# Eight-core Perceiver layer: low weight halves moved from GpSimd to VectorE, and similarities ahead of position entries

## The chip, the cores and the metric

The kernel runs on one Trainium2 chip as one program on 8 cores; each core computes one of the 8 batch elements and no core talks to another. The metric is the device time in microseconds (us) of the slowest core.

## The reference

For every batch element, x is 64 tokens of width 256, the context 1601 rows of width 256. Three sub-layers follow each other, each added to x:

```python
x = x + xattn(layernorm(x), ctx)     # 3 rounds of slot attention with a GRU
x = x + attn(layernorm(x))           # 16 heads of 64, with position entries ("cope")
x = x + ffn(layernorm(x))            # 8 experts, the 2 best are weighed in

def cope(q, sim, pos_emb):           # sim = q k^T * scale, 64 x 64 per head
    P = minimum(reverse_cumsum(sigmoid(sim)), 63)
    E = q @ pos_emb                  # one entry per position
    w = P - floor(P)
    return w * E[ceil(P)] + (1 - w) * E[floor(P)]
# attention: softmax(sim + cope) @ v, then @ Wout + b_out
```

## The kernel before, in words

Every engine has its own instruction list, written by hand; semaphores (`wait_ge`, `then_inc`) are the only order between engines, and each engine works through its list in the order of the code. So an instruction that waits holds everything behind it on its engine.

**Rounds.** `for s in range(ITERS)` runs three rounds (s = 0, 1, 2; "rounds two and three" are s = 1 and 2). In each, TensorE (PE) makes scores, ScalarE (ACT) takes exponentials, VectorE (DVE) normalises them in `softmax(s)`, PE sums the update U over the 13 row groups of the context in `update(s)` (L813), and DVE divides it in `take_update` (rden L1248, upd L1249). PE turns upd (L859), ACT takes its high 16-bit half u16 (L557), DVE the low half in `low_update` (L1253), PE makes the gates, ACT takes the tanh of them, and `new_state` on DVE ends the round: g1 L1259, cand L1260, keep L1262, zh L1263, mix L1265, the new state h32 L1266.

**Weight halves.** The query and key weights of the second sub-layer, `aqk32` (2 weights x C = 2 row halves, four chunks k of 128x1024 f32), are needed as a high and a low float16 half, `aqk16`. ACT scales each chunk (`scale_weights`, L481) and rounds it (`high_weights`, L487, which raises `aw_hi`). GpSimd (POOL) subtracts in `low_weights(k)` (L360, raises `aw_lo`): chunks 0 and 1 in round two, chunks 2 and 3 in round three, after the last `a_done` of the round. PE waits for four `aw_lo` before the projections, and so does SyncE (SP) before it loads expert 4 over `aqk32`.

**Attention.** After a norm (`ln_...(1)`), PE projects queries and keys for heads in two halves g = 0, 1 (`project`, 96 matmuls on L656). ACT copies the queries (L572), DVE the keys (`kT`, L1333). `sims(g)` (L894) makes 8 similarity matmuls into bank 4+g (`SIM[g]`, with kT moving) and 8 position-entry matmuls into bank 6+g (`EP[g]`, with pos_tab moving), all 64x64 and f32. They stand in turn, a similarity matmul on one row half r of the array and an entry matmul on the other. One semaphore, `sim_full`, tells of both. ACT then makes gates from SIM (`half_gates`, L577) and copies EP twice (`both_tables`, L580 and L581). DVE turns gates into positions (L1388 to L1383) and picks entries in five steps (L1417, ACT copying in `move`, L594, between them); `neighbours(g)` (L1436, L1438) makes the two interpolation parts. PE meanwhile makes values (L907), then runs matmuls on zeros whose result nobody reads (`idle`, L663), which keep it active, then REST (L918, L919, after ACT's `even_cast` L602), more idle matmuls, and the six adds into the scores (L925): two entries, then up and down part of each half. `largest(g)` (L1443) on DVE starts the softmax of the heads.

A f32 matmul leaves two records in the trace, so 32 matmuls of `sims` are 64 records.

Of the kernel before, what the change touches and what calls it, by code (L numbers as in the profile page):

```python
# [19 lines left out]
ALU = mybir.AluOpType  # L20
# [19 lines left out]
def perceiver_program(nc, d, shapes):  # L40

    N, D, M, H, DH, E, F = shapes
    C = D // P
# [12 lines left out]
    with ExitStack() as ctx:  # L56
# [119 lines left out]
        def over(words, dt=F32):  # L176
# [56 lines left out]
            h_turned x1b_done x_split_hi x_split_lo xT32_done q_proj k_proj v_proj q_taken k_taken v_taken  # L233
            sim_full gate_tanh gate_made pads_made tab_made moved picked up_done down_part cope_added
            logit_done p_exp p_done aT_full aT_done
# [10 lines left out]
         h_turned, x1b_done, x_split_hi, x_split_lo, xT32_done, q_proj, k_proj, v_proj, q_taken, k_taken,  # L246
         v_taken, sim_full, gate_tanh, gate_made, pads_made, tab_made, moved, picked, up_done, down_part, cope_added,
         logit_done, p_exp, p_done, aT_full,
# [50 lines left out]
        def _(sp):  # L299
# [17 lines left out]
            for e in range(E):  # L317
                if e == 0:

                    sp.wait_ge(h_ready, ITERS + 1)  # L320
                elif e == LATE:

                    sp.wait_ge(aw_lo, 2 * C)
                elif e == LATE + 3:

                    sp.wait_ge(k_proj, 2)
                sp.dma_start(gu_of(e), d["gu"][e]).then_inc(in_ex[e], 16)
                sp.dma_start(dn_of(e), d["dn"][e]).then_inc(in_ex[e], 16)
# [6 lines left out]
        def _(pool):  # L335
# [14 lines left out]
            def ln_scale(n):  # L350
# [3 lines left out]
                                   ALU.pow).then_inc(ln_r_done, 1)  # L354

            def low_weights(k):

                w, c = divmod(k, C)
                pool.wait_ge(aw_hi, k + 1)
                pool.tensor_tensor(aqk16[:, w, 1, c], aqk32[:, w, c], aqk16[:, w, 0, c],  # L360
                                   ALU.subtract).then_inc(aw_lo, 1)

# [41 lines left out]
            for s in range(ITERS):  # L404
# [5 lines left out]
                if s == 0:  # L410
                    row_norms(0)
                    row_norms(1)
                    row_table(0)
                    row_norms(2)
                    pool.wait_ge(A_lo, C)
                    for gate in SPLIT_ORDER:
                        scaled_state_weights(gate)
                    for gate in SPLIT_ORDER:
                        low_state_weights(gate)
                else:  # L420
                    row_table(s)

                    pool.wait_ge(a_done, 4 * s + 4)
                    for k in range((s - 1) * C, s * C):
                        low_weights(k)
            ln_scale(1)
# [5 lines left out]
        def _(act):  # L432
# [145 lines left out]

            def both_tables(g):
                act.activation(tab[:, 0, hv[g], 0:N], EP[g], ACT.Copy)  # L580
                act.activation(tab[:, 1, hv[g], 0:N], EP[g], ACT.Copy).then_inc(tab_made, 1)  # L581

            half_gates(0)
            both_tables(0)
            half_gates(1)
            act.wait_ge(gate_tanh, 2)
            act.activation(gate[:, hv[1]], gate[:, hv[1]], ACT.Copy, bias=-0.5, scale=0.5).then_inc(gate_made, 1)
            both_tables(1)

# [61 lines left out]
        def _(pe):  # L651
# [224 lines left out]
            pe.wait_ge(x_split_lo, 1)  # L876
            pe.wait_ge(aw_lo, 2 * C)

            def project(w, out, g, done):
# [3 lines left out]
                last.then_inc(done, 1)  # L883

            def sims(g):

                pe.wait_ge(q_taken, g + 1)
                pe.wait_ge(k_taken, g + 1)
                for r0 in range(2):
                    for i in range(HT4):  # L890
                        t = g * HT4 + i
                        for out, r, mov in ((SIM[g], r0, kT[:, t]), (EP[g], 1 - r0, pos_tab[:])):
                            rows = slice(r * DH, (r + 1) * DH)
                            last = pe.matmul(out[rows, i], qT[rows, t], mov[rows], start=(i == 0), stop=(i == HT4 - 1))  # L894
                last.then_inc(sim_full, 1)

            for g in range(2):
                project(0, QP, g, q_proj)
                project(1, KP, g, k_proj)
            pe.wait_ge(in_pos, 16)  # L900
            sims(0)
            pe.wait_ge(xT32_done, 1)
            pe.wait_ge(in_av, 16)
# [6 lines left out]

            sims(1)
            values(0)
            values(C - 1).then_inc(v_proj, 1)

            idle(3, 22)

# [3 lines left out]
            idle(3, 2)  # L920
            pe.wait_ge(picked, 8)
            idle(3, 3)

# [120 lines left out]
        def _(dve):  # L1044
# [78 lines left out]
            def state_scale_start(s):  # L1123
                dve.wait_ge(ms_full, s + 1)
                dve.tensor_scalar(hms[0:N], HMS, 1e-6, None, ALU.add).then_inc(ms_read, 1)

            def low_query(s):
                dve.wait_ge(q_hi, s + 1)
# [158 lines left out]
            for s in range(ITERS):  # L1287
# [10 lines left out]
                if s == 0:  # L1298
# [12 lines left out]
                    shift_down(s)  # L1311
                softmax(s)
                take_update(s)
                if s == 0:
                    low_ih(1, 0)
                    low_ih(1, 1)
                low_update(s)
                new_state(s)

# [6 lines left out]
            ln_variance(1)  # L1326
            ln_normal(1, x1[:])
            dve.wait_ge(x_split_hi, 1)
            dve.tensor_tensor(xT16[:, 1], T, xT16[:, 0], ALU.subtract).then_inc(x_split_lo, 1)
# [247 lines left out]
```

## Time and profile before

| | before |
|---|---|
| three runs, us | 122.14, 131.14, 131.32 |
| median, us | 131.14 |
| the profiled execution, us | 121.85 |
| its span on the slowest core (core 4), us | 119.5 |
| spans of the 8 cores, us | 118.5 to 119.5 |
| PE busy | 107.7 us, 90% of the span |
| DVE busy | 71.2 us, 60% |
| ACT busy | 55.4 us, 46% |
| POOL busy | 28.0 us, 23% |

The span is the time from the first to the last instruction; the 2.35 us between it and the execution's own time lie around it. Busy shares are averages over the whole span, and PE's contains the idle matmuls. In a row of the timeline stand start, duration, engine, line, operation, what is written and read, shapes, the count, and in brackets how long the engine sat idle ahead of it and who released it. A DVE or ACT row's duration runs to the write's end; the next instruction may begin a little before that.

### The profile page before, as it was taken

The page shows a single profiled execution, that of the slowest core. Times are in us where ns is not written, and L with a number is a line of the kernel's source. Part 1 is how long each engine was busy: PE and PEld are TensorE (multiplying, and loading weights), DVE is VectorE, ACT ScalarE, POOL GpSimd, SP SyncE. Part 2 cuts the span into 40 slices and gives each one's busy share as a digit, 9 for nine tenths or more (in the row PEclk, how much of TensorE's full clock was granted, in tenths as well). Part 3 has the DMA queues.
Part 4 walks back from the last instruction along what each step waited for, and adds up shares of the span by engine and source line. Part 5 has one row for each costly group of instructions (what it writes and reads, how often), then busy time and mean ns, then how long its engine had stood idle before and what let it go on. Part 6 is the DMA issues. An engine that isn't in the chain of part 4 may idle for free.

```text
span 119.5 us, 3272 instructions; the slowest of 8 cores (118.5 to 119.5 us)
## 1 busy us (share of the span) xinstructions
PE 107.7 (90%) x1316; PEld 69.3 (58%) x1316; DVE 71.2 (60%) x248; ACT 55.4 (46%) x173; POOL 28.0 (23%) x36
## 2 busy tenths in 40 slices
PE   5978989988896998969989998999899999999992
PEld 2556857667496854957634953456373335555581
DVE  5289597895559646595473369995533673323210
ACT  4017999991379933699500271722410123131320
POOL 4052087996030291304901000000001000000000
PEclk9999999999999999999999999999999999999999
DMA  3999999997000000000029999999999995000000
GB/s 60 227 289 258 347 374 335 313 304 312 8 5 0 5 0 0 5 0 5 0 58 396 336 271 307 339 333 299 347 322 354 335 339 195 1 0 5 3 0 22
DMA packets 4925, 21.24 MB, mean 178 GB/s; under 512 B 941, under 2 KB 1455, under 8 KB 3503
## 3 DMA queue, kind: packets, MB, share of 16 engines
q1 hardware_dynamic: 4623, 20.77, 53.6%
q10 hardware_dynamic: 288, 0.27, 0.7%
q8 instruction: 10, 0.16, 0.6%
q14 instruction: 4, 0.03, 0.1%
HBM read 20.97 MB, written 0.07 MB: 176 GB/s over the span
## 4 chain that ended last, share of the span: by engine, by line
PE 40%; issue 27%; DVE 19%; ACT 7%; POOL 5%; POOLq 1%; DVEq 0%
PE bank L1000 12%; PE bank L656 6%; PE bank L1019 6%; PE bank L663 6%; PE bank L813 4%; ACT aqk L445 2%; PE bank L1009 2%; POOL arena L392 2%; DVE e L1149 2%; DVE mx L1155 1%; DVE e L1202 1%; ACT e L495 1%; POOL A L385 1%; DVE arena L1279 1%; PE bank L747 1%
## 5 line engine op out<-in xcount | busy, mean ns | idle before, releaser
L663 PE MATMUL bank<-idle 128*128 128x512 f16 x103 | 27.7, 402 | 2.1 <-DVE idle L1082 1.2
L663 PEld LDWEIGHTS bank<-idle 128*128 128x128 f16 x103 | 10.1, 106 | 13.7 <-issue 4.9
L813 PE MATMUL bank<-arena,e 128*64 128x129 f32 x156 | 9.9, 276 | 2.2 <-DVE e L1202 2.2
L495 ACT ACTIVATE e<-e,shift,rinv 128x64 f32<-128x64 f32 x27 | 11.5, 429 | 0.4 <-DVE shift L1162 0.4
L360 POOL TENSOR_TENSOR aqk<-aqk 128x1024 f16<-128x1024 f32 x4 | 8.4, 2132 | 11.6 <-ACT aqk L487 5.9
L813 PEld LDWEIGHTS bank<-arena,e 128*64 128x64 f32 x156 | 8.5, 135 | 3.5 <-DVE e L1202 3.2
L353 POOL TENSOR_TENSOR ln_r<-ln_var,minus_half 128x1 f32<-128x1 f32 x3 | 1.7, 566 | 35.0 <-DVE ln_var L1063 35.0
L640 ACT ACTIVATE arena<-bank 128x256 f32<-128x256 f32 x8 | 3.1, 384 | 12.7 <-PE bank L1000 12.7
L1491 DVE SCALAR_TENSOR_TENSOR arena<-arena,bank 128x256 f32<-128x256 f32 x8 | 3.4, 420 | 9.0 <-ACT arena L640 9.0
L656 PE MATMUL bank<-q,arena 128*128 128x64 f16 x234 | 8.0, 193 | 0.7 <-DVE arena L1279 0.6
L656 PEld LDWEIGHTS bank<-q,arena 128*128 128x128 f16 x234 | 7.4, 98 | 1.8 <-DVE arena L1279 1.2
L656 PE MATMUL bank<-h,arena 128*128 128x64 f16 x144 | 6.4, 193 | 1.2 <-DVE h L1269 0.9
L1000 PE MATMUL bank<-gu_early,arena 128*64 128x512 f32 x32 | 7.3, 597 | 0.0
L656 PEld LDWEIGHTS bank<-h,arena 128*128 128x128 f16 x144 | 5.5, 98 | 2.6 <-DVE h L1269 1.9
L704 PE MATMUL bank<-arena 128*128 128x512 f32 (+1 forms) x16 | 5.6, 491 | 0.0
L495 ACT ACTIVATION_READ_ACCUMULATOR e<-e,shift,rinv 128x1 f32 x27 | 5.1, 189 | 0.0
L1019 PEld LDWEIGHTS bank<-dn_early,arena 128*64 128x64 f32 x64 | 3.8, 137 | 2.3 <-issue 2.3
L1279 DVE TENSOR_TENSOR arena<-bank,arena 128x512 f16<-128x512 f32 (+1 forms) x7 | 4.4, 646 | 1.2 <-ACT arena L440 1.2
L1508 DVE SCALAR_TENSOR_TENSOR arena<-arena,bank 128x256 f32<-128x256 f32 x8 | 3.8, 481 | 1.6 <-PE bank L1009 1.4
L1202 DVE TENSOR_TENSOR e<-e,rw 128x256 f32<-128x256 f32 (+2 forms) x12 | 4.5, 375 | 0.4
L633 ACT ACTIVATE arena<-bank 128x512 f32<-128x512 f32 (+1 forms) x5 | 2.6, 512 | 4.2 <-PE bank L1009 4.2
L445 ACT ACTIVATE aqk<-arena 128x256 f16<-128x256 f32 x11 | 4.4, 409 | 0.0
(203 smaller groups left out, 214.4 us busy)
## 6 DMA issues: line engine op xcount, KB each, us to landing
gu_early<-in_gu SPq DMA_DIRECT2D x4, 1024.0 KB, 11.6
aqk<-in_aqk SPq DMA_DIRECT2D x1, 2048.0 KB, 19.5
dn_early<-in_dn SPq DMA_DIRECT2D x4, 512.0 KB, 13.6
aqk<-in_gu SPq DMA_DIRECT2D x2, 1024.0 KB, 24.0
arena<-in_gu SPq DMA_DIRECT2D x2, 1024.0 KB, 26.1
arena<-in_ctx_main SPq DMA_DIRECT2D x3, 516.0 KB, 7.8
av<-in_av SPq DMA_DIRECT2D x1, 1024.0 KB, 21.4
wo<-in_wo SPq DMA_DIRECT2D x1, 1024.0 KB, 20.2
```

The costliest lines, as they stand in the source:

```text
L360: pool.tensor_tensor(aqk16[:, w, 1, c], aqk32[:, w, c], aqk16[:, w, 0, c], ALU.subtract).then_inc(aw_lo, 1)
L445: ins = act.activation(junk[:, t].rearrange("p (c n) -> p c n", c=C), X[:, t, :, 0:P], ACT.Square, accum_out=ms[:, t:t + 1])
L495: ins = act.activation(e32[:, t], e32[:, t], ACT.Exp, scale=rinv[:, t:t + 1], bias=shift[:, t:t + 1], accum_out=sm[:, t:t + 1])
L656: ins = pe.matmul(out, stat(a, c), mov(b, c), start=(first and i == 0), stop=(last and i == len(todo) - 1))
L663: pe.matmul(bank[:, b, :], idle16[:, 0:P], idle16[:], start=True, stop=True)
L704: last = pe.matmul(FOLD[e][part], wv[:, o, e * P:(e + 1) * P], wihT[:, o, g0:g1], start=(o == 0), stop=(o == C - 1))
L813: last = pe.matmul(U[c * N:(c + 1) * N], e32[:, t], X[:, t, c], start=(t == 0), stop=(t == MT - 1))
L1000: last = pe.matmul(UP[e % UPS][h * N:(h + 1) * N], x3T[:, c * N:(c + 1) * N], gu_of(e)[:, c, h].rearrange("p g n -> p (g n)"), start=(c == 0),
L1019: last = pe.matmul(OUT[c * N:(c + 1) * N], hidT[:, e % 4, j, h * N:(h + 1) * N], dn_of(e)[:, f, c], start=(e == 0 and f == 0), stop=(e == ...
L1202: dve.tensor_tensor(e32[:, t0:t1], e32[:, t0:t1], bc(rw[:, t0:t1]), ALU.mult).then_inc(a_done, 1)
L1279: dve.tensor_tensor(XT16[:, 1, :, t0 * P:t1 * P], XTP[g], XT16[:, 0, :, t0 * P:t1 * P], ALU.subtract).then_inc(XT_lo, 1)
L1508: dve.scalar_tensor_tensor(hid[:, k], sg[:, k], share[:, e:e + 1], UP[e % UPS][:, FH:2 * FH], ALU.mult, ALU.mult).then_inc(hid_done, 1)
```

## The change

GpSimd's `low_weights` is gone, and with it its wait for `a_done`. VectorE gets a `low_weights(k, n0, n1)` with the same subtraction over columns n0 to n1. It is called at five places: after `softmax(s)` in rounds two and three (a whole chunk of 1024 columns), between `take_update` and `low_update` in round two (512), between `low_update` and `new_state` in rounds two and three (512), and in the attention's norm after `ln_normal(1)` (the last 512). `aw_lo` now counts to 6. On PE all similarity matmuls come first (`sims(0)`, `sims(1)`), then the entries of both halves (`entries`, own semaphore `ep_full`); within each, the two row halves r stand in turn and write one and the same bank. ACT makes both halves' gates before the tables. Of the idle matmuls, 3 ahead of REST and 3 behind it go, with the wait for `picked` between them.

```diff
...
@@ -320,7 +320,7 @@
                     sp.wait_ge(h_ready, ITERS + 1)
                 elif e == LATE:
 
-                    sp.wait_ge(aw_lo, 2 * C)
+                    sp.wait_ge(aw_lo, 3 * C)
                 elif e == LATE + 3:
 
                     sp.wait_ge(k_proj, 2)
...
@@ -352,13 +352,6 @@
                 pool.wait_ge(ln_var_done, n + 1)
                 pool.tensor_tensor(ln_r[:, n:n + 1], ln_var[:, n:n + 1], minus_half[:, 0:1],
                                    ALU.pow).then_inc(ln_r_done, 1)
-
-            def low_weights(k):
-
-                w, c = divmod(k, C)
-                pool.wait_ge(aw_hi, k + 1)
-                pool.tensor_tensor(aqk16[:, w, 1, c], aqk32[:, w, c], aqk16[:, w, 0, c],
-                                   ALU.subtract).then_inc(aw_lo, 1)
 
             def row_norms(k):
 
...
@@ -419,10 +412,6 @@
                         low_state_weights(gate)
                 else:
                     row_table(s)
-
-                    pool.wait_ge(a_done, 4 * s + 4)
-                    for k in range((s - 1) * C, s * C):
-                        low_weights(k)
             ln_scale(1)
 
             ln_scale(2)
...
@@ -577,14 +566,15 @@
                 act.activation(gate[:, hv[g]], SIM[g], ACT.Tanh, scale=0.5).then_inc(gate_tanh, 1)
 
             def both_tables(g):
+                act.wait_ge(ep_full, g + 1)
                 act.activation(tab[:, 0, hv[g], 0:N], EP[g], ACT.Copy)
                 act.activation(tab[:, 1, hv[g], 0:N], EP[g], ACT.Copy).then_inc(tab_made, 1)
 
             half_gates(0)
-            both_tables(0)
             half_gates(1)
             act.wait_ge(gate_tanh, 2)
             act.activation(gate[:, hv[1]], gate[:, hv[1]], ACT.Copy, bias=-0.5, scale=0.5).then_inc(gate_made, 1)
+            both_tables(0)
             both_tables(1)
 
             def move(g, i):
...
@@ -874,7 +864,7 @@
             idle(0, 3)
             pe.wait_ge(x_split_hi, 1)
             pe.wait_ge(x_split_lo, 1)
-            pe.wait_ge(aw_lo, 2 * C)
+            pe.wait_ge(aw_lo, 3 * C)
 
             def project(w, out, g, done):
                 for i, t in enumerate(range(g * HT4, (g + 1) * HT4)):
...
@@ -882,23 +872,31 @@
                                  lambda b, c: xT16[:, b, c * N:(c + 1) * N], i == 0, i == HT4 - 1)
                 last.then_inc(done, 1)
 
+            def head_products(g, out, mov_of):
+
+                for i in range(HT4):
+                    t = g * HT4 + i
+                    for r in range(2):
+                        rows = slice(r * DH, (r + 1) * DH)
+                        last = pe.matmul(out[rows, i], qT[rows, t], mov_of(t)[rows], start=(i == 0),
+                                         stop=(i == HT4 - 1))
+                return last
+
             def sims(g):
-
                 pe.wait_ge(q_taken, g + 1)
                 pe.wait_ge(k_taken, g + 1)
-                for r0 in range(2):
-                    for i in range(HT4):
-                        t = g * HT4 + i
-                        for out, r, mov in ((SIM[g], r0, kT[:, t]), (EP[g], 1 - r0, pos_tab[:])):
-                            rows = slice(r * DH, (r + 1) * DH)
-                            last = pe.matmul(out[rows, i], qT[rows, t], mov[rows], start=(i == 0), stop=(i == HT4 - 1))
-                last.then_inc(sim_full, 1)
+                head_products(g, SIM[g], lambda t: kT[:, t]).then_inc(sim_full, 1)
+
+            def entries(g):
+                pe.wait_ge(in_pos, 16)
+                head_products(g, EP[g], lambda t: pos_tab[:]).then_inc(ep_full, 1)
 
             for g in range(2):
                 project(0, QP, g, q_proj)
                 project(1, KP, g, k_proj)
-            pe.wait_ge(in_pos, 16)
             sims(0)
+            sims(1)
+            entries(0)
             pe.wait_ge(xT32_done, 1)
             pe.wait_ge(in_av, 16)
 
...
@@ -908,18 +906,16 @@
                                      stop=(c == C - 1))
                 return last
 
-            sims(1)
+            entries(1)
             values(0)
             values(C - 1).then_inc(v_proj, 1)
 
-            idle(3, 22)
+            idle(3, 19)
 
             pe.wait_ge(even_cast, 1)
             pe.matmul(REST, ident, pos, start=True, stop=False)
             pe.matmul(REST, ident, fr, start=False, stop=True).then_inc(rest_made, 1)
             idle(3, 2)
-            pe.wait_ge(picked, 8)
-            idle(3, 3)
 
             def into_scores(g, part, last=False):
                 return pe.matmul(SIM[g].rearrange("p t n -> p (t n)"), ident, part, start=False, stop=last,
...
@@ -1123,6 +1119,13 @@
             def state_scale_start(s):
                 dve.wait_ge(ms_full, s + 1)
                 dve.tensor_scalar(hms[0:N], HMS, 1e-6, None, ALU.add).then_inc(ms_read, 1)
+
+            def low_weights(k, n0, n1):
+
+                w, c = divmod(k, C)
+                dve.wait_ge(aw_hi, k + 1)
+                dve.tensor_tensor(aqk16[:, w, 1, c, n0:n1], aqk32[:, w, c, n0:n1], aqk16[:, w, 0, c, n0:n1],
+                                  ALU.subtract).then_inc(aw_lo, 1)
 
             def low_query(s):
                 dve.wait_ge(q_hi, s + 1)
...
@@ -1310,11 +1313,18 @@
                     peak(s, 1)
                     shift_down(s)
                 softmax(s)
+                if s:
+                    low_weights(C * (s - 1), 0, H * DH)
                 take_update(s)
                 if s == 0:
                     low_ih(1, 0)
                     low_ih(1, 1)
+                elif s == 1:
+                    low_weights(C * s - 1, 0, H * DH // 2)
                 low_update(s)
+                if s:
+                    half = H * DH // 2
+                    low_weights(C * s - 1, half * (2 - s), half * (3 - s))
                 new_state(s)
 
 
...
@@ -1325,6 +1335,7 @@
             dve.tensor_tensor(x1b[:], x1[:], bo[:], ALU.add).then_inc(x1b_done, 1)
             ln_variance(1)
             ln_normal(1, x1[:])
+            low_weights(2 * C - 1, H * DH // 2, H * DH)
             dve.wait_ge(x_split_hi, 1)
             dve.tensor_tensor(xT16[:, 1], T, xT16[:, 0], ALU.subtract).then_inc(x_split_lo, 1)
             dve.tensor_copy(xT32, T).then_inc(xT32_done, 1)
```

The order on DVE in round two, from the end of the softmax to the new state, before (`aqk` is aqk16 and aqk32, `e` e32, `bank` PSUM):

```order
L1202 TENSOR_TENSOR e<-e,rw 128x128
L1248 RECIPROCAL rden<-bank 128x1
L1249 TENSOR_SCALAR upd<-bank,rden 128x128
L1253 TENSOR_TENSOR u<-bank,u 128x128
L1259 SCALAR_TENSOR_TENSOR g<-rz,bank 128x128
L1260 SCALAR_TENSOR_TENSOR cand<-g,bank 128x128
```

and the same stretch of the changed kernel:

```order
L1205 TENSOR_TENSOR e<-e,rw 128x128
L1127 TENSOR_TENSOR aqk<-aqk 128x1024
L1251 RECIPROCAL rden<-bank 128x1
L1252 TENSOR_SCALAR upd<-bank,rden 128x128
L1127 TENSOR_TENSOR aqk<-aqk 128x512
L1256 TENSOR_TENSOR u<-bank,u 128x128
L1127 TENSOR_TENSOR aqk<-aqk 128x512
L1262 SCALAR_TENSOR_TENSOR g<-rz,bank 128x128
```

Three subtractions stand between instructions of the round that were neighbours. In round three the second of them is missing.

The order on PE from the projections to the six adds, before (`kT` moving is a similarity, `pos_tab` moving an entry; 32 rows on L894 in this alternation):

```order
L656 MATMUL bank<-arena,aqk 128x64 x96
L894 MATMUL bank<-kT,arena 64x64
L894 MATMUL bank<-pos_tab,arena 64x64
...
L907 MATMUL bank<-av,arena 64x512 x4
L663 MATMUL bank<-idle 128x512 x22
L918 MATMUL bank<-arena,const 128x512
L919 MATMUL bank<-arena,const 128x512
L663 MATMUL bank<-idle 128x512 x5
L925 MATMUL bank<-arena,const 128x256 x6
```

and in the changed kernel:

```order
L646 MATMUL bank<-arena,aqk 128x64 x96
L881 MATMUL bank<-kT,arena 64x64 x16
L881 MATMUL bank<-pos_tab,arena 64x64 x16
L905 MATMUL bank<-av,arena 64x512 x4
L653 MATMUL bank<-idle 128x512 x19
L916 MATMUL bank<-arena,const 128x512
L917 MATMUL bank<-arena,const 128x512
L653 MATMUL bank<-idle 128x512 x2
L921 MATMUL bank<-arena,const 128x256 x6
```

The 32 small matmuls are the same in number, sorted by what they make; 6 of the 27 idle matmuls are gone.

## Rows read from the trace of the kernel before

**Rows 1.** The page's second part: 40 slices of 2.99 us, tenths of busy time

```profile
PEclk9999999999999999999999999999999999999999
DMA  3999999997000000000029999999999995000000
```

**Rows 2.** Timeline, VectorE in round two, around the waits for other engines

```profile
40.57 0.29 DVE L1202 TENSOR_TENSOR e<-e,rw 128x128 f32<-128x128 f32 x1
41.89 0.17 DVE L1248 RECIPROCAL rden<-bank 128x1 f32<-128x1 f32 x1 [1.02 <-PE bank L813]
...
43.18 0.29 DVE L1253 TENSOR_TENSOR u<-bank,u 128x128 f16<-128x128 f32 x1 [0.73 <-ACT u L557]
44.27 0.29 DVE L1259 SCALAR_TENSOR_TENSOR g<-rz,bank 128x128 f32<-128x128 f32 x1 [0.80 <-PE bank L656]
```

**Rows 3.** Timeline, VectorE in round one: the widest subtraction into float16

```profile
13.74 0.69 DVE L1279 TENSOR_TENSOR arena<-bank,arena 128x512 f16<-128x512 f32 x1 [1.20 <-ACT arena L440]
```

**Rows 4.** Timeline, round three: ScalarE's rounding, and who waits for the update

```profile
54.35 1.04 ACT L487 ACTIVATE aqk<-aqk 128x1024 f16<-128x1024 f32 x1
...
56.33 0.17 DVE L1248 RECIPROCAL rden<-bank 128x1 f32<-128x1 f32 x1 [1.02 <-PE bank L813]
```

**Rows 5.** Line L1262 (keep) over the three rounds: ns min/median/max, first and last start

```profile
L1262 DVE TENSOR_SCALAR keep<-rz x3: 227/387/523, 30.6 to 59.3; 128x128 f32<-128x128 f32 x3
```

**Rows 6.** Timeline, rounds two and three: GpSimd's subtractions beside keep and zh

```profile
44.86 0.39 DVE L1262 TENSOR_SCALAR keep<-rz 128x128 f32<-128x128 f32 x1
44.91 0.31 ACT L565 ACTIVATE new<-cand 128x128 f32<-128x128 f32 x1
45.17 0.28 DVE L1263 SCALAR_TENSOR_TENSOR zh<-rz,h 128x128 f32<-128x128 f32 x1
...
57.62 2.13 POOL L360 TENSOR_TENSOR aqk<-aqk 128x1024 f16<-128x1024 f32 x1
...
59.31 0.52 DVE L1262 TENSOR_SCALAR keep<-rz 128x128 f32<-128x128 f32 x1
59.36 0.31 ACT L565 ACTIVATE new<-cand 128x128 f32<-128x128 f32 x1
59.76 0.28 DVE L1263 SCALAR_TENSOR_TENSOR zh<-rz,h 128x128 f32<-128x128 f32 x1
```

**Rows 7.** Timeline, VectorE after the attention's norm

```profile
64.73 0.29 DVE L1329 TENSOR_TENSOR arena<-bank,arena 128x128 f16<-128x128 f32 x1 [0.73 <-ACT arena L569]
```

**Rows 8.** Timeline, TensorE from the first similarity to the six adds

```profile
68.01 0.27 PE L894 MATMUL bank<-kT,arena 64*64 64x64 f32 x1
68.02 0.27 PE L894 MATMUL bank<-pos_tab,arena 64*64 64x64 f32 x1
...
70.03 1.94 PE L907 MATMUL bank<-av,arena 128*64 128x512 f32 x8
...
73.87 3.61 PE L663 MATMUL bank<-idle 128*128 128x512 f16 x16 [0.51 <-issue]
77.32 1.02 PE L918 MATMUL bank<-arena,const 128*128 128x512 f32 x2
...
79.03 1.24 PE L663 MATMUL bank<-idle 128*128 128x512 f16 x5
80.11 2.75 PE L925 MATMUL bank<-arena,const 128*128 128x256 f32 x12
```

**Rows 9.** Timeline, VectorE and ScalarE in the same stretch

```profile
68.12 0.42 DVE L1333 TENSOR_SCALAR kT<-bank 128x256 f32<-128x256 f32 x1 [0.91 <-PE bank L656]
...
69.73 0.29 DVE L1388 TENSOR_SCALAR arena<-arena 128x256 f32<-128x256 f32 x1 [1.19 <-ACT arena L577]
...
75.52 0.61 ACT L602 ACTIVATE arena<-arena 128x512 f32<-128x512 int16 x1
...
78.41 0.78 DVE L1417 COPY_PREDICATED arena<-arena 128x252 f32<-128x252 int16 x2 [0.20 <-ACT arena L594]
...
79.75 0.42 DVE L1436 SCALAR_TENSOR_TENSOR arena<-bank,arena 128x256 f32<-128x256 f32 x1
...
82.11 0.42 DVE L1443 TENSOR_REDUCE arena<-bank 128x4 f32<-128x256 f32 x1 [0.95 <-PE bank L925]
```

More of the change, by code:

```diff
@@ L233, in perceiver_program @@
             h_turned x1b_done x_split_hi x_split_lo xT32_done q_proj k_proj v_proj q_taken k_taken v_taken
-            sim_full gate_tanh gate_made pads_made tab_made moved picked up_done down_part cope_added
+            sim_full ep_full gate_tanh gate_made pads_made tab_made moved picked up_done down_part cope_added
             logit_done p_exp p_done aT_full aT_done
@@ L246, in perceiver_program @@
          h_turned, x1b_done, x_split_hi, x_split_lo, xT32_done, q_proj, k_proj, v_proj, q_taken, k_taken,
-         v_taken, sim_full, gate_tanh, gate_made, pads_made, tab_made, moved, picked, up_done, down_part, cope_added,
+         v_taken, sim_full, ep_full, gate_tanh, gate_made, pads_made, tab_made, moved, picked, up_done, down_part, cope_added,
          logit_done, p_exp, p_done, aT_full,
```

## The prediction

> **What bounds the kernel now.** I first read the page's slices [rows 1]: TensorE has its full granted clock (2.4 GHz) in all 40 of them, and the transfers end in slice 34, before 34 x 2.99 = 101.6 us. So the second load of weights is in some 18 us ahead of the end, and a core that reaches its experts a little sooner finds the data. The kernel is a chain of short steps between engines, and what counts is what each waits for. So I went on to the timeline of each engine, in the three places that the change touches.
>
> In a round, VectorE has three waits between the softmax and the new state [rows 2]: about 1.02 us for the update's last matmul, 0.73 us for ScalarE's half of it, 0.80 us for the gates. The norm of the attention has another of 0.73 us [rows 7]. After each of them VectorE is the next link of the chain, so work put there is free only up to its length.
>
> In the attention two chains run side by side. VectorE goes from the gates (69.73) through the picks to the neighbour parts (79.75) almost without a wait [rows 9]. TensorE goes through 64 records of small matmuls, values, idle matmuls, REST, five more idle matmuls and the six adds [rows 8]. They meet in `largest`, which VectorE starts at 82.11 after 0.95 us of waiting for the adds [rows 9]. Look at who is late: the first up part exists at 79.75 + 0.42 = 80.17, but TensorE starts its six adds only at 80.11, and the two entries come first. Twelve records lie between 80.11 and the end of the stream near 82.70, so an add is about 0.43 us, and the first up part is taken at 80.11 + 0.86 = 80.97, 0.8 us after it was ready. The picks were done at 78.41 + 0.78 = 79.19. So TensorE's own idle matmuls hold the attention up, not VectorE.
>
> **The change, part by part.** Sums are made against the profiled execution, 121.85 us. The three runs shown are 122.14, 131.14 and 131.32; it lies 0.2% under the lowest and 7% under the median. I forecast for executions of that kind; one of the longer kind would be longer by the same share.
>
> *The size of a piece.* No row shows a subtraction of 1024 columns on VectorE. The nearest is 0.69 us for 512 columns into float16 [rows 3]; the last softmax step, 128 columns, takes 0.29 [rows 2]. The slope is 0.40 / 384 = 1.04 ns a column, so 1024 columns take 1.22. The next instruction begins about 0.07 before an end (59.31 + 0.52 = 59.83 against zh at 59.76) [rows 6]. From above the piece is bounded by GpSimd's own 2.13 us [rows 6], from below by nothing under this slope; I take 1.22, as it is the same engine and kind.
>
> *Round two.* The softmax ends at 40.57 + 0.29 = 40.86 [rows 2]; the piece runs from 40.79 to 42.01, and rden can start at 41.94 instead of 41.89: +0.05. The two pieces of 512 (0.69) fit into 0.73 and 0.80 [rows 2]: 0.
>
> *Round three.* Here the first piece waits for ScalarE's rounding, which ends at 54.35 + 1.04 = 55.39 [rows 4]. So it runs from about 55.42 to 56.64, and rden starts at 56.57 instead of 56.33: +0.24. Queued behind it stand rden and upd, and TensorE's turn waits for those. The 512 piece is hidden as above. In the norm, the last piece (0.69) lies in a wait of 0.73 for ScalarE [rows 7]: 0. If it came out longer, the projections would start later by the excess, since TensorE waits for `aw_lo` and the split alike; SyncE, which also waits for it, has four experts' transfers ahead in the queue.
>
> *What GpSimd gives back.* `keep` takes 0.23 us in round one, 0.39 and 0.52 in rounds two and three [rows 5]; in the latter GpSimd's subtraction lies beside it and ends at 57.62 + 2.13 = 59.75, `keep` at 59.83 [rows 6]. So `keep` is held until GpSimd is done. With 0.23 in all rounds zh starts 0.15 sooner in round two and 0.29 in round three. ScalarE's candidate, the other input of the next step, is there at 44.91 + 0.31 = 45.22 and at 59.67, ahead of zh's new ends (45.30 and 59.75) [rows 6]. So both count: -0.44. Rounds together: 0.29 - 0.44 = -0.15.
>
> *Similarities first.* The 64 records run in pairs, one on each row half of the array, 0.01 us apart; 32 pairs take 70.03 - 68.01 = 2.02, or 0.063 a pair [rows 8]. If two similarity matmuls pair as well as a similarity and an entry do, `sims(0)` is 8 pairs instead of 16: gates come 0.50 sooner. `sims(1)` needs kT at 68.12 + 0.42 = 68.54 [rows 9], ready for TensorE near 68.59, while it is free at 68.51: TensorE loses 0.08. VectorE's chain moves by the 0.50: the first up part is there at 80.17 - 0.50 = 79.67, for TensorE near 79.72. ScalarE copies the tables later than before, but the first pick comes five microseconds after the gates.
>
> *Six idle matmuls fewer.* Five take 80.11 - 79.03 = 1.08, so 0.216 each [rows 8], six 1.30. REST would start at 77.32 - 0.65 + 0.08 = 76.75; its input, ScalarE's cast, is there at 75.52 + 0.61 - 0.50 = 75.63 [rows 9], so TensorE doesn't wait. The adds start at 80.11 - 1.30 + 0.08 = 78.89 (picks done at 79.19 - 0.50 = 78.69), and the first up part is taken at 78.89 + 0.86 = 79.75, just after it is there (79.72). Before it was 80.97: -1.22. The other three adds follow without a gap, and all behind them shifts with them. The removed wait for `picked` cost nothing, since the idle matmuls behind it already ran later.
>
> **Sum:** 121.85 - 1.22 - 0.15 = 120.48, so 120.5 us, 1.1% less.
>
> **The rivals.**
>
> *One bank, no pairs (slower than before).* Today the two records of a pair write different banks; in the changed kernel both row halves write the same one, and no row here shows such a pair. If they can't run together, 64 records take 64 x 0.063 = 4.04 instead of 2.02. `sims(0)` then ends when it does today, so the gates gain nothing, and TensorE is later by 2.02 - 1.30 = 0.72: 121.85 + 0.72 - 0.15 = 122.4. It ends slower than before once the small matmuls lose over 1.30 + 0.15 = 1.45 us. For it speaks that every pair in the rows has two banks; against it, that the two write different partitions. The Trainium skill (TensorEngine Tiling (Array Packing), Restrictions and Gotchas) says that different row tiles write to different PSUM banks and can't access the same one at once. By that rule this rival is what happens.
>
> *The gain is smaller.* TensorE's idle matmuls don't run evenly: there is a pause of 0.51 us "issue" inside them [rows 8]. If such a pause grows or falls elsewhere, or if `sims(0)` brings half of its 0.50, the adds or the parts come some 0.3 to 0.8 later than reckoned: 120.8 to 121.3, say 121.1.
>
> *Pieces at GpSimd's pace.* Let 1024 columns take 2.13 and 512 half of that, 1.07 (1.00 until the next may begin). The whole chunks then cost 0.05 + 0.91 and 0.24 + 0.91, the 512 pieces 1.00 less their cover: 0.27 (0.73) in round two and the norm, 0.20 (0.80) in rounds two and three. That is 3.05 instead of 0.29, so 123.2. The row of the same engine [rows 3] speaks against it.
>
> *The clock.* With fewer idle matmuls TensorE could lose its full clock. At half of it the six adds alone would take 2.6 us more: 123.1. The slices show no dip anywhere [rows 1], and the idle matmuls that stay still close up to REST.
>
> **How the numbers follow.** My forecast (120.1 to 120.8) has 0.60, one bank without pairs 0.20, the smaller gain 0.12, pieces at GpSimd's pace 0.03, the clock 0.03, others 0.02. The range 119.9 to 122.5 takes in the first three and the few tenths by which executions differ, about nine in ten; without the one-bank case it would leave out nearly three in ten. Two per cent of 121.85 is 2.4 us, about what a measurement of this kernel can tell from no change. All of the first three cases lie within it: same 0.88. Faster needs twice the reckoned gain, 0.06; slower needs two of the costly cases at once or the clock in more than the adds, 0.06.
>
> **What would show it.** In the changed profile: the 1024 pieces at 1.2 us and rden 0.05 and 0.24 later against the softmax's end; `keep` at 0.23 in all rounds; first gate 0.5 sooner after the first similarity; values starting about 2.1 us after it (4.0 in the one-bank case, with records one after the other instead of in pairs); the first up part taken as it appears; `largest` 1.2 sooner, counted from the first similarity. If the small matmuls take over 3.5 us, the forecast is wrong in its main term; if `keep` stays long, GpSimd wasn't its cause.

## The result, and the profile after

The changed kernel takes 0.9892 of the time of before (95% interval 0.9865 to 0.9919): 121.44 us against 122.87, medians of 15 runs each. On both sides some executions take about 130 us, as the two longer of the first three did, and the ratio leaves them out. The profiled execution takes 121.01 us (121.85 before), its span is 118.9 us on core 2 (119.5 on core 4). The forecast was 120.5 us in a range of 119.9 to 122.5, on a base of 121.85, so 0.989 of it.

The page of the changed kernel, its first line and two rows of its second part:

```profile
span 118.9 us, 3260 instructions; the slowest of 8 cores (117.6 to 118.9 us)
PEclk9999999999999999999999999999999999999999
DMA  3898999998200000000006999999999999200000
```

The clock stays full and the loads end in slice 35, still before 35 x 2.97 = 104 us, as in [rows 1].

A warning on reading the two traces side by side: the softmax of round two ends 0.64 us later in the second (41.21 against 40.57 [rows 2]), in code that the change doesn't touch. The cores of one execution lie as far apart: rden of round two starts between 41.51 and 42.41 us on the eight cores before, and between 41.39 and 42.56 in the changed kernel. So places are compared as distances from the nearest untouched instruction, not as clock times.

**Rounds.** VectorE in rounds two and three of the changed kernel, timeline:

```profile
41.21 0.29 DVE L1205 TENSOR_TENSOR e<-e,rw 128x128 f32<-128x128 f32 x1
41.42 1.22 DVE L1127 TENSOR_TENSOR aqk<-aqk 128x1024 f16<-128x1024 f32 x1
42.56 0.16 DVE L1251 RECIPROCAL rden<-bank 128x1 f32<-128x1 f32 x1
42.75 0.35 DVE L1252 TENSOR_SCALAR upd<-bank,rden 128x128 f32<-128x128 f32 x1
43.02 0.68 DVE L1127 TENSOR_TENSOR aqk<-aqk 128x512 f16<-128x512 f32 x1
43.83 0.29 DVE L1256 TENSOR_TENSOR u<-bank,u 128x128 f16<-128x128 f32 x1
44.04 0.68 DVE L1127 TENSOR_TENSOR aqk<-aqk 128x512 f16<-128x512 f32 x1
44.93 0.29 DVE L1262 SCALAR_TENSOR_TENSOR g<-rz,bank 128x128 f32<-128x128 f32 x1 [0.21 <-PE bank L646]
...
55.50 0.29 DVE L1205 TENSOR_TENSOR e<-e,rw 128x128 f32<-128x128 f32 x1
55.92 1.22 DVE L1127 TENSOR_TENSOR aqk<-aqk 128x1024 f16<-128x1024 f32 x1
57.06 0.16 DVE L1251 RECIPROCAL rden<-bank 128x1 f32<-128x1 f32 x1
```

The pieces take 1.22 and 0.68 us. From the softmax's last step to rden are now 1.35 us in round two (1.32 before) and 1.56 in round three (1.32, from 55.01 to 56.33): +0.03 and +0.24. The 512 pieces leave the gates' wait at 0.21 us instead of 0.80 [rows 2], and are free. Line L1265 (keep), ns min/median/max, the answer to [rows 5]:

```profile
L1265 DVE TENSOR_SCALAR keep<-rz x3: 226/226/227, 31.2 to 60.0; 128x128 f32<-128x128 f32 x3
```

**Attention.** TensorE, then VectorE, in the changed kernel, timeline, the answers to [rows 8] and [rows 9]:

```profile
68.43 1.36 PE L881 MATMUL bank<-kT,arena 64*64 64x64 f32 x32
69.60 1.13 PE L881 MATMUL bank<-pos_tab,arena 64*64 64x64 f32 x32
70.66 1.94 PE L905 MATMUL bank<-av,arena 128*64 128x512 f32 x8
...
74.56 2.97 PE L653 MATMUL bank<-idle 128*128 128x512 f16 x13 [0.56 <-issue]
77.36 1.02 PE L916 MATMUL bank<-arena,const 128*128 128x512 f32 x2
...
79.51 2.75 PE L921 MATMUL bank<-arena,const 128*128 128x256 f32 x12
```

```profile
69.68 0.29 DVE L1399 TENSOR_SCALAR arena<-arena 128x256 f32<-128x256 f32 x1 [0.71 <-ACT arena L566]
...
79.68 0.42 DVE L1447 SCALAR_TENSOR_TENSOR arena<-bank,arena 128x256 f32<-128x256 f32 x1
...
81.50 0.42 DVE L1454 TENSOR_REDUCE arena<-bank 128x4 f32<-128x256 f32 x1 [0.41 <-PE bank L921]
```

Counted from the first similarity, which is the common mark of this stage (us; the last two columns are work of VectorE):

| kernel | values | REST | adds | neighbour parts | `largest` |
|---|---|---|---|---|---|
| before | 2.02 | 9.31 | 12.10 | 11.74 | 14.10 |
| changed | 2.23 | 8.93 | 11.08 | 11.25 | 13.07 |
| order alone | 2.22 | 9.72 | 12.51 | 11.70 | 14.51 |
| idle matmuls alone | 2.01 | 8.21 | 10.90 | 11.74 | 13.45 |
| both, no pieces | 2.23 | 8.61 | 10.76 | 11.27 | 12.98 |
| row halves apart | 2.69 | 8.67 | 10.82 | 11.54 | 13.26 |
| split and 18 idle | 2.23 | 8.67 | 10.82 | 11.26 | 12.97 |

The parts come 0.49 sooner, the adds 1.02, `largest` 1.03. It is the meeting point of the two chains, and on these cores it waits for TensorE before as after.

The table has the slowest core of each execution, and not all cores are alike. On the slowest core before, TensorE pauses for 0.51 us inside its idle matmuls, the row marked "issue" in [rows 8]; on five of the eight cores of the same execution it doesn't. Core 1 before, TensorE and VectorE, timeline:

```profile
67.78 0.27 PE L894 MATMUL bank<-kT,arena 64*64 64x64 f32 x1
...
71.67 4.92 PE L663 MATMUL bank<-idle 128*128 128x512 f16 x22
...
79.52 0.42 DVE L1436 SCALAR_TENSOR_TENSOR arena<-bank,arena 128x256 f32<-128x256 f32 x1
...
81.23 0.42 DVE L1443 TENSOR_REDUCE arena<-bank 128x4 f32<-128x256 f32 x1 [0.30 <-PE bank L925]
```

and VectorE on core 6 of the changed kernel, whose first similarity starts at 67.27:

```profile
78.53 0.41 DVE L1447 SCALAR_TENSOR_TENSOR arena<-bank,arena 128x256 f32<-128x256 f32 x1
...
80.23 0.42 DVE L1454 TENSOR_REDUCE arena<-bank 128x4 f32<-128x256 f32 x1 [0.30 <-PE bank L921]
```

On both, `largest` stands 1.7 behind the first part, with a wait of 0.30 that only covers the last add: VectorE is the later chain. Counted from the first similarity, `largest` by core:

| kernel | cores without a pause that counts | the others |
|---|---|---|
| before | 13.45 to 13.46, five cores | 13.88, 14.10, 14.34 |
| order alone | 13.65, four cores | 13.99, 14.05, 14.27, 14.51 |
| idle matmuls alone | 13.43 to 13.45, all eight | |
| both, no pieces | 12.96 to 12.98, all eight | |
| changed | 12.96 to 12.98, six cores | 13.06, 13.07 |

So the attention gains 0.48 us on a core without a pause, all of it from the earlier gates, and 1.03 between the two slowest cores, on both of which TensorE pauses: six idle matmuls fewer leave room for the pause.

### The profile page after: what moved, and what is told of

It reads as the page before. It is cut to its first block, busy times and chain, and to the rows that moved or that the text cites. A ratio compares the mean times of both kernels' runs of the same rounds, so it can differ in the third digit from the quotient of the medians.

```text
span 118.9 us, 3260 instructions; the slowest of 8 cores (117.6 to 118.9 us)
## 1 busy us (share of the span) xinstructions
PE 107.8 (91%) x1310; PEld 69.5 (58%) x1310; DVE 75.0 (63%) x254; ACT 55.5 (47%) x173; POOL 19.9 (17%) x32
## 4 chain that ended last, share of the span: by engine, by line
PE 41%; issue 27%; DVE 15%; ACT 8%; POOL 6%; POOLq 1%; DVEq 0%
PE bank L996 12%; PE bank L646 6%; PE bank L1015 6%; PE bank L653 5%; ACT e L484 3%; ACT aqk L434 2%; PE bank L1005 2%; POOL arena L385 2%; PE bank L803 2%; PE bank L674 1%; POOL A L378 1%; POOL rinv L363 1%; DVE arena L1282 1%; DVE e L1152 1%; DVE mx L1158 1%
## 5 line engine op out<-in xcount | busy, mean ns | idle before, releaser
L653 PE MATMUL bank<-idle 128*128 128x512 f16 x97 | 26.8, 409 | 2.2 <-DVE idle L1078 1.2
L1127 DVE TENSOR_TENSOR aqk<-aqk 128x512 f16<-128x512 f32 (+1 forms) x6 | 5.2, 861 | 0.1
L402 POOL TENSOR_TENSOR hr<-hms,minus_half 64x1 f32<-64x1 f32 x3 | 1.7, 558 | 17.5 <-DVE hms L1121 17.5
```

Source lines behind the costliest of these rows:

```text
L653: pe.matmul(bank[:, b, :], idle16[:, 0:P], idle16[:], start=True, stop=True)
L1127: dve.tensor_tensor(aqk16[:, w, 1, c, n0:n1], aqk32[:, w, c, n0:n1], aqk16[:, w, 0, c, n0:n1], ALU.subtract).then_inc(aw_lo, 1)
```

## The experiments

The first four ran together and split the change. Each differs from the kernel before only by the hunks named.

**Pieces alone**: all hunks on `low_weights` and `aw_lo`, nothing of the attention.

```diff
+                if s:
+                    low_weights(C * (s - 1), 0, H * DH)
                 take_update(s)
```

> The kernel before with the low halves moved to VectorE alone; similarities, entries and idle matmuls as before. My theory: `keep` at 0.23 us in all rounds gives 0.44, the late rden (0.05 in round two, 0.24 in round three) takes 0.29, so 0.15 us less, ratio 0.999. Rival: the pieces bring most of the whole gain (1.3 us of 122), ratio near 0.990. Second rival: the pieces cost, ratio over 1.002.

Ratio 0.9975 (0.9947 to 1.0002). The time alone can't tell 0.15 us from nothing or from 0.3, but it rules out that the pieces bring the bulk. The trace has `keep` at 0.23 in all three rounds.

**Order alone**: `head_products`, `sims`, `entries`, `ep_full` and ScalarE's order, with 22 and 5 idle matmuls.

```diff
+            sims(0)
+            sims(1)
+            entries(0)
...
+            entries(1)
...
             idle(3, 22)
```

> The kernel before with similarities first and both gates ahead of the tables alone; 22 + 5 idle matmuls and the wait for `picked` stay, GpSimd keeps its subtractions. My theory: VectorE's chain is 0.5 us earlier, but TensorE's idle matmuls hold the six adds where they were, and its small matmuls take 0.2 more, so no gain: 0.1 to 0.2 us more, ratio 1.001. Rival: the gates are what the attention waits for, 0.5 us less, ratio 0.996.

Ratio 1.0027 (0.9997 to 1.0058), so no gain. TensorE there, timeline:

```profile
74.41 3.61 PE L664 MATMUL bank<-idle 128*128 128x512 f16 x16 [0.71 <-issue]
77.86 1.02 PE L927 MATMUL bank<-arena,const 128*128 128x512 f32 x2
...
80.65 2.75 PE L934 MATMUL bank<-arena,const 128*128 128x256 f32 x12
```

In the table the adds are 0.41 later than before, and `largest` with them, though the gates came sooner: VectorE's neighbour parts even had to wait 0.36 us for REST. Of the 0.41, 0.20 are a longer pause (0.71 against 0.51) and 0.21 the small matmuls; on the cores without a pause `largest` is 0.20 later than before. The order by itself only makes VectorE wait longer.

**Idle matmuls alone**: 19 and 2, no wait for `picked`, similarities and entries in turn.

```diff
-            idle(3, 22)
+            idle(3, 19)
...
             idle(3, 2)
-            pe.wait_ge(picked, 8)
-            idle(3, 3)
```

> The kernel before with the six idle matmuls and the wait for `picked` taken out alone. My theory: the adds start 1.3 us sooner (near 78.8 of the profile of before), but the first up part is ready for TensorE only at 80.2, so the path gains 80.97 - 80.22 = 0.75 us, ratio 0.994, and TensorE is seen waiting for VectorE ahead of the third add. Rival: the whole 1.2 us comes from the idle matmuls, ratio 0.990. Second rival: TensorE loses its full clock with less idle work, slower.

Ratio 0.9959 (0.9925 to 0.9992). TensorE there, timeline:

```profile
79.58 1.13 PE L923 MATMUL bank<-arena,const 128*128 128x256 f32 x4 [0.32 <-DVE arena L1415]
80.89 1.99 PE L923 MATMUL bank<-arena,const 128*128 128x256 f32 x8 [0.18 <-DVE arena L1434]
```

TensorE now waits twice: 0.32 us for the picks and 0.18 for the first up part (L1434). `largest` is 0.65 us sooner in the table. I had foreseen the second wait, not the first, and 0.75 us. On all eight cores `largest` now stands where it stood before on the cores without a pause: the edit takes away what the pause cost, and nothing else.

**Order and idle matmuls**, GpSimd's subtractions as before: the hunks of both.

```diff
+            sims(0)
+            sims(1)
...
-            idle(3, 22)
+            idle(3, 19)
```

> Both changes of the attention, GpSimd keeping its subtractions in rounds two and three. My theory: the attention's part alone, 1.0 to 1.2 us less, ratio 0.991; more than idle matmuls alone (0.75) and order alone (none) make together, because each takes away what holds the other. Rival: the two add up without that, 0.6 us, ratio 0.995.

Ratio 0.9904 (0.9871 to 0.9938), 1.2 us. The two alone give 1.0027 and 0.9959, together 0.9986 if they only added up. By the table: -1.12 for `largest`, against +0.41 and -0.65; on the cores without a pause -0.48, against +0.20 and 0. Either one alone leaves the other chain late.

The next four ran on another chip, together; runs of the kernel before took some 123.3 us there. In its executions and in those of the four, many cores had a mean granted clock of 0.97 to 0.99, and the intervals are wider.

**Row halves apart**: the changed kernel with the two loops of `head_products` exchanged.

```diff
-                for i in range(HT4):
-                    t = g * HT4 + i
-                    for r in range(2):
+                for r in range(2):
+                    for i in range(HT4):
+                        t = g * HT4 + i
```

> The changed kernel with one difference: within a head_products call all four matmuls on one row half come first, then the four on the other, so neighbours are on the same row half. My theory: only neighbours on different row halves run together, so the 64 records take near 3.7 to 4.0 us instead of 2.2, values start 1.6 us later, the adds as well, and the time is near the 122.4 us of my one-bank case: 1.5 us more than the changed kernel, ratio to before 1.00. Rival: TensorE pairs them in another way or its time is set by weight loads, and nothing changes (ratio 0.989).

Ratio 0.9896 (0.9837 to 0.9955). My theory falls. TensorE there, timeline:

```profile
68.70 1.44 PE L881 MATMUL bank<-kT,arena 64*64 64x64 f32 x29
...
69.93 0.27 PE L881 MATMUL bank<-pos_tab,arena 64*64 64x64 f32 x1
69.98 0.22 PE L881 MATMUL bank<-kT,arena 64*64 64x64 f32 x1
70.03 0.22 PE L881 MATMUL bank<-pos_tab,arena 64*64 64x64 f32 x1
...
71.39 1.94 PE L905 MATMUL bank<-av,arena 128*64 128x512 f32 x8
```

Values start 2.69 us after the first similarity, not 4. Similarities on one row half still run while entries on the other have begun, so records of the second group move up beside the tail of the first. The cost is 0.46 us in that stage; `largest` is only 0.19 us later than in the table's changed kernel, but this core had no pause inside the idle matmuls. Core without a pause against core without a pause it is 0.28 later (13.24 to 13.26 against 12.96 to 12.98), which the ratios are too wide to show.

**GpSimd busy**: the changed kernel, where GpSimd also makes the four subtractions at their old places, into a spare tile.

```diff
+                    pool.wait_ge(a_done, 4 * s + 4)
+                    for k in range((s - 1) * C, s * C):
+                        w, c = divmod(k, C)
+                        pool.wait_ge(aw_hi, k + 1)
+                        pool.tensor_tensor(spare16[:, k % 2], aqk32[:, w, c], aqk16[:, w, 0, c],
+                                           ALU.subtract).then_inc(spare_made, 1)
```

> The changed kernel, and GpSimd again makes the four subtractions at their old places, into a spare tile that nobody reads (the output is unchanged). My theory: `keep` on VectorE is long again (0.39 to 0.52 us) because it is held until GpSimd's instruction ends, and 0.3 to 0.45 us of the gain is lost: ratio to before 0.992 to 0.993. VectorE's own subtractions (two inputs from SBUF, beside GpSimd's) might be held too: then rden is later by up to 1 us a round, ratio near 1.00. Rival: `keep` was long for another reason and stays at 0.23 us, ratio 0.989.

Ratio 1.0365 (1.0297 to 1.0434), 4.5 us slower than before. VectorE there, then GpSimd, timeline:

```profile
43.11 2.15 DVE L1136 TENSOR_TENSOR aqk<-aqk 128x512 f16<-128x512 f32 x1
...
45.39 2.41 DVE L1136 TENSOR_TENSOR aqk<-aqk 128x512 f16<-128x512 f32 x1
...
64.07 1.63 DVE L1274 TENSOR_SCALAR keep<-rz 128x128 f32<-128x128 f32 x1
```

```profile
41.68 5.57 POOL L422 TENSOR_TENSOR spare<-aqk 128x1024 f16<-128x1024 f32 x2 [5.75 <-DVE e L1214]
...
59.98 5.64 POOL L422 TENSOR_TENSOR spare<-aqk 128x1024 f16<-128x1024 f32 x2 [6.54 <-ACT aqk L485]
```

VectorE's 512 columns take 2.15 and 2.41 us instead of 0.68, `keep` 1.63 instead of 0.23 (it ends at 65.70, GpSimd's pair at 65.62), and GpSimd's two take 5.6 instead of 4.2. Each holds the other. So GpSimd was the cause of the long `keep`, and the pieces are cheap on VectorE only because GpSimd is quiet. My estimate of "up to 1 us a round" for the held pieces was too low: from rden to the new state are 6.44 and 5.25 us, where the changed kernel has 3.75 in both rounds, so 4.19 us more. Not all of the loss is the hold. Behind the long waits TensorE's granted clock falls, on this core to 0.58 between 52 and 55 us, and its mean is 0.951; core 6 of the same execution kept the full clock and has a span of 122.4 us against this core's 126.3. How the loss divides between the two was not measured.

**Round three's chunk in two halves** (c1), and **18 idle matmuls** (c2), both on the changed kernel:

```diff
-                if s:
-                    low_weights(C * (s - 1), 0, H * DH)
+                if s == 1:
+                    low_weights(0, 0, H * DH)
+                elif s == 2:
+                    low_weights(C, 0, H * DH // 2)
                 take_update(s)
...
+                else:
+                    low_weights(C, H * DH // 2, H * DH)
                 low_update(s)
```

> The changed kernel, with round three's first chunk in two halves: 512 columns ahead of rden, 512 between the update and its low half, where nothing stood. My theory: rden in round three waits only for TensorE again, 0.24 us less than the changed kernel: ratio to before 0.987. Rival: the time is the same as the changed kernel's, as ScalarE's rounding held that place anyway (ratio 0.989).

```diff
-            idle(3, 19)
+            idle(3, 18)
```

> The changed kernel with 18 instead of 19 idle matmuls ahead of REST. In its profile the first up part is ready at 80.10 us and taken at 79.51 + 0.86 = 80.37, so TensorE is still late by 0.2. My theory: 0.2 us less than the changed kernel, ratio to before 0.987. Rival: no gain, ratio 0.989, as VectorE is the later one in most executions.

Ratios 0.9835 (0.9791 to 0.9879) and 0.9875 (0.9828 to 0.9922): the intervals overlap with each other and with the changed kernel's. The split was run again beside it, alone and with 18 idle matmuls.

**The changed kernel, both edits, and the split alone**, on one chip with the next one:

> The changed kernel itself, beside the next three on one chip: ratio 0.989 (0.986 to 0.992).

> The changed kernel with round three's first chunk in two halves (512 columns ahead of rden, 512 between the update and its low half) and 18 instead of 19 idle matmuls ahead of REST. My theory: 0.22 us from round three, and up to 0.2 from the idle matmul in executions in which TensorE pauses inside them: ratio to before 0.986 to 0.987, the fastest of the four. Rival: no better than the changed kernel, 0.989.

> The split alone, 19 idle matmuls. My theory: 0.22 us less than the changed kernel, ratio to before 0.987; rden in round three 1.32 us behind the softmax's last step instead of 1.56. Rival: 0.989.

Ratios 0.9881 (0.9860 to 0.9903) for the changed kernel, 0.9830 (0.9812 to 0.9848) with both edits, 0.9852 (0.9830 to 0.9874) with the split alone. VectorE in round three of the split alone, timeline:

```profile
55.50 0.29 DVE L1205 TENSOR_TENSOR e<-e,rw 128x128 f32<-128x128 f32 x1
55.91 0.69 DVE L1127 TENSOR_TENSOR aqk<-aqk 128x512 f16<-128x512 f32 x1
56.82 0.17 DVE L1251 RECIPROCAL rden<-bank 128x1 f32<-128x1 f32 x1 [0.21 <-PE bank L803]
```

rden stands 1.32 us behind the softmax's end again, and waits for TensorE, not for the piece. With both edits the kernel is the fastest of all: 120.34 us median against 121.01 for the changed one, 0.7 us less, its interval clear of the changed kernel's. The split alone has 120.50, and its interval overlaps with both, so what each edit brings by itself is not shown by the times. The idle matmul brings nothing where TensorE isn't late: `largest` stands 12.97 us behind the first similarity with both edits, as on six cores of the changed kernel. In the profiled execution of the split alone the slowest core had a pause of 1.08 us and `largest` at 13.59.

**No idle matmuls ahead of REST**, on the changed kernel:

```diff
-            idle(3, 19)
```

> The changed kernel without the 19 idle matmuls ahead of REST, so TensorE stands idle between the values and REST for some 3 us. My theory: the adds can start no sooner than the picks and parts allow, so 0.2 us is the most it can gain; the granted clock shows whether idle work was needed: if it falls to its lower level behind that gap, the adds and head products take up to twice as long and the time is 2 us or more above the changed kernel's (ratio near 1.00 or more). Rival: the clock stays full and the ratio is 0.987.

Four executions took 122.50, 122.62, 123.19 and 127.18 us, against a median of 121.01; by the two shorter ones it is 1.5 us slower. Busy time by stretch there (TensorE first; PEclk is the granted clock), then TensorE's timeline:

```profile
73.00:76.00 3.00, 0.00 (x0) 0.00 (x0) 2.80 (x12) 1.21 (x5) 0.00 (x0) 0.82 1.02 332
76.00:79.00 3.00, 2.88 (x4) 1.31 (x5) 2.61 (x9) 2.01 (x7) 0.00 (x0) 0.50 1.00 345
79.00:82.00 3.00, 3.00 (x8) 1.67 (x6) 2.18 (x7) 0.00 (x0) 0.00 (x0) 0.54 0.98 315
82.00:85.00 3.00, 2.60 (x13) 1.67 (x12) 1.44 (x4) 1.18 (x9) 0.00 (x0) 1.00 1.03 366
```

```profile
76.12 2.07 PE L916 MATMUL bank<-arena,const 128*128 128x512 f32 x2 [3.53 <-ACT arena L592]
```

TensorE stands idle for 3.53 us, and REST, the two idle matmuls behind it and the first of the adds then run at 1.2 GHz (0.50). From the first similarity to `largest` are 14.73 us on this core, 1.76 more than the 12.97 of the changed kernel run beside it; on three cores it is 14.73 to 14.76 and on the other five, where the clock was low for a shorter time, 13.45 to 13.64. The 19 idle matmuls compute nothing that is used, and together they are worth 1.5 us here.

## Why the prediction was right, and where it wasn't

The direction and the size hold: 0.989 forecast, 0.9892 measured. That the two agree so closely is in part luck, as the terms were off in both directions. By steps, from the traces:

- **Price of a piece.** Reckoned 1.22 for 1024 columns, measured 1.22; 0.69 for 512, measured 0.68.
- **Late rden.** Reckoned +0.05 and +0.24, measured +0.03 and +0.24. The 512 pieces and the last one in the norm are free: from the new state (60.81) to the first similarity (68.43) are 7.62 us, as before.
- **What GpSimd gives back.** Reckoned 0.44. From rden to the new state's row are 3.75 us in both rounds (42.56 to 46.31, 57.06 to 60.81), where before they were 3.92 and 4.06 (41.89 to 45.81, 56.33 to 60.39): 0.48. Rounds together -0.21, not -0.15. That `keep` was held by GpSimd is shown by the run with GpSimd busy, where the hold comes back. The rival of pieces at GpSimd's pace is out.
- **The attention, the mis-sized term.** I had "-1.22" with TensorE losing "0.08" in the small matmuls; it is -1.03, and TensorE loses 0.21. The wait for kT costs it more than the 0.08 reckoned, as values start 2.23 us after the first similarity instead of 2.02; and REST stands 6.70 behind values, where 7.29 less three idle matmuls would be 6.64. So the first up part is ready at 80.10 and taken at 79.51 + 0.86 = 80.37. TensorE remains the later one at that add, by 0.22 us, where I had the two meet within 0.03. At `largest` it costs only 0.10: six cores of the same execution, with a short pause or none, have it at 12.96 to 12.98 instead of 13.07. That is as early as VectorE allows, so even with TensorE in time the gain on this core would have been 1.13 and not 1.22.
- **Who was late before.** "TensorE's own idle matmuls hold the attention up, not VectorE" was read on the slowest core and holds where TensorE pauses. On five of eight cores VectorE was already the later one, and there the attention gains 0.48. The term of 1.22 stood on a pause of 0.51 us in one execution; that the timed ratio bears it out means that the slowest core is usually one that pauses, which fits both profiled executions and was not counted over more.
- **That both halves of it are needed** was the structure of the sum, and the first four runs show it: the order alone makes `largest` later, and the idle matmuls alone bring 0.65, all of it the pause's, against 1.12 together.
- **The one-bank rival**, given 0.20, is out: both groups write one bank from two row halves, and 32 records take 1.06 to 1.17 us. Its price, "64 x 0.063", was seen in no run. Without the alternation of row halves the matmuls lose only 0.46 us, as a group on the other row half starts beside the tail of the last. The Trainium skill (TensorEngine Tiling (Array Packing), Restrictions and Gotchas) says that different row tiles can't access one PSUM bank at the same time; here, where the two write different partitions of the bank, the trace doesn't agree, and the measurement decides.
- **The clock rival** is out for this change, as PEclk is full in all 40 slices, but the run without 19 idle matmuls shows that it was real: the same mechanism, 1.5 us, with a gap of 3.5 us.

Added up from the traces: -0.21 - 1.03 = -1.24 us, against 0.0108 x 122.87 = 1.33 timed. The spans of the two profiled executions differ by only 0.6 (119.5 and 118.9), because of the 0.64 us by which the second came late into round two; why it did is not settled, but it lies ahead of the first changed instruction and within what the cores of one execution differ by.

What stays open is TensorE's pause "issue" inside the idle matmuls. On the slowest core it was between 0.19 and 1.08 us in nine profiled executions (0.51 before, 0.56 in the changed kernel, 1.08 with the split alone), and absent in four; within one execution some cores have it and some don't. It sets whether TensorE or VectorE is late in the attention, so it decides what an idle matmul more or less is worth. I didn't try its cause.

## What to carry to other kernels

Where two chains meet, read which of them the meeting instruction waits for, and by how much the other is ahead: shortening the one that is ahead gives nothing until the other follows, and then both gains come at once. Work moved into an engine's wait costs only what sticks out of it, so cut it to the wait's length and look at when its input is ready; half a chunk ahead of rden and half behind it was free where a whole one cost 0.24 us. Idle matmuls keep the clock up, and every one that runs past the moment when the next real input is ready delays it. And look at more than the slowest core: here it was the one with a pause, and the other cores show a different chain late.

## What the runs showed of the hardware that I had not expected

- VectorE and GpSimd, both subtracting two tensors in SBUF, hold each other: 512 columns 2.15 and 2.41 us instead of 0.68, GpSimd's 1024 columns 2.8 us instead of 2.1. `keep`, with one input in SBUF, is held as well. The Trainium skill (SBUF — State Buffer, SBUF: two separate sides) has a GpSimd instruction and a VectorE instruction that has two SBUF inputs, or runs in a 2-port performance mode, take a shared port pair in turn, each for its whole length; the trace agrees, with `keep` ending within 0.1 us of GpSimd's instruction.
- Matmuls on two row halves of the array overlap also when they don't stand in turn: with four of one half ahead of four of the other, 64 records take 2.69 us, not twice the 2.02 of strict turns. They don't start in the order of the code either: in that trace the first entry starts at 69.93 us, and a similarity that stands ahead of it in the code at 69.98.
- In a gap of 3.53 us without a matmul (72.59 to 76.12) the granted clock falls; it is at 0.50 from 76 to 79 us, 0.54 from 79 to 82, and full again from 82 us on, while matmuls ran without a pause from 76.12. The cores with the same gap differ in how long the low clock lasts: mean clock 0.972 on three of them, 0.986 on the other five.
